# A recurrent stage of an eight-layer kernel: which engine forms the products

## The edit

In `dots`, the four products of the last query (kq 3) pass from GpSimd to VectorE, as its fourth product, issued after the take of unit 6 of the next chunk. In `combine_values`, GpSimd no longer takes part: VectorE forms the weighted values of steps 1 and 2 itself, each right before its sums, and step 3's product moves to after the output of step 1. The double buffers of the products and two semaphores go.

```diff
-    POOLS = (("kk", 1), ("kq", 0), ("kq", 1), ("kq", 3))
-    DVES = (("kk", 2), ("kk", 3), ("kq", 2))
+    POOLS = (("kk", 1), ("kq", 0), ("kq", 1))
+    DVES = (("kk", 2), ("kk", 3), ("kq", 2), ("kq", 3))
...
-        @block.gpsimd
-        def _(pool):
-            pool.wait_ge(coef_done, 1)
-            with pool.Fori(0, TPB // 2) as i:
-                for half in range(2):
-                    b = i * 2 + half
-                    for t, prod in ((1, prod1), (2, prod2)):
-                        pool.wait_ge(v_out, b * STEPS + (t + 3))
-                        pool.tensor_tensor(heads(prod[:, half, :, :]), heads(v[:, half, 0:t + 1, :]),
-                                           of_tile(b, t, t + 1), ALU.mult).then_inc(scaled, 1)
...
+                def weigh(t, prod):
+                    dve.wait_ge(v_out, b * STEPS + (t + 3))
+                    dve.tensor_tensor(heads(prod[:, :, :]), heads(v[:, half, 0:t + 1, :]), of_tile(b, t, t + 1),
+                                      ALU.mult).then_inc(scaled, 1)
+                    dve.wait_ge(scaled, b * 3 + t)
...
                 if not first:
                     add_output(b - 1, STEPS - 1)
-                dve.wait_ge(v_out, b * STEPS + (STEPS + 2))
-                dve.tensor_tensor(heads(prod3[:, :, :]), heads(v[:, half, :, :]), of_tile(b, 3, 4),
-                                  ALU.mult).then_inc(scaled3, 1)
-                dve.wait_ge(scaled, b * 2 + 1)
+                weigh(1, prod1)
                 room(1)
-                dve.tensor_tensor(mixed[:, 1, :], prod1[:, half, 0, :], prod1[:, half, 1, :], ALU.add).then_inc(mixed_done, 1)
+                dve.tensor_tensor(mixed[:, 1, :], prod1[:, 0, :], prod1[:, 1, :], ALU.add).then_inc(mixed_done, 1)
                 add_output(b, 0)
-                dve.wait_ge(scaled3, b + 1)
-                dve.tensor_tensor(prod3[:, 0:2, :], prod3[:, 0:2, :], prod3[:, 2:4, :], ALU.add).then_inc(summing, 1)
-                dve.wait_ge(scaled, b * 2 + 2)
-                dve.tensor_tensor(prod2[:, half, 0, :], prod2[:, half, 0, :], prod2[:, half, 1, :], ALU.add).then_inc(summing, 1)
+                weigh(2, prod2)
+                dve.tensor_tensor(prod2[:, 0, :], prod2[:, 0, :], prod2[:, 1, :], ALU.add).then_inc(summing, 1)
+                dve.wait_ge(summing, b * 2 + 1)
+                room(2)
+                dve.tensor_tensor(mixed[:, 0, :], prod2[:, 0, :], prod2[:, 2, :], ALU.add).then_inc(mixed_done, 1)
+                add_output(b, 1)
+                weigh(3, prod3)
+                dve.tensor_tensor(prod3[:, 0:2, :], prod3[:, 0:2, :], prod3[:, 2:4, :], ALU.add).then_inc(summing, 1)
                 dve.wait_ge(summing, b * 2 + 2)
-                room(2)
-                dve.tensor_tensor(mixed[:, 0, :], prod2[:, half, 0, :], prod2[:, half, 2, :], ALU.add).then_inc(mixed_done, 1)
-                add_output(b, 1)
                 room(3)
                 dve.tensor_tensor(mixed[:, 1, :], prod3[:, 0, :], prod3[:, 1, :], ALU.add).then_inc(mixed_done, 1)
                 add_output(b, 2)
```

More of the change, by code:

```diff
@@ L2042, in combine_values @@
         v = k.sb(f"{tag}_v", [P, 2, STEPS, FW])
-        prod1 = k.sb(f"{tag}_prod1", [P, 2, 2, FW])
-        prod2 = k.sb(f"{tag}_prod2", [P, 2, 3, FW])
+        prod1 = k.sb(f"{tag}_prod1", [P, 2, FW])
+        prod2 = k.sb(f"{tag}_prod2", [P, 3, FW])
         prod3 = k.sb(f"{tag}_prod3", [P, 4, FW])
@@ L2059, in combine_values @@
         chain = k.sem(f"{tag}_chain")
-        coef_done = k.sem(f"{tag}_coef_done")
         ht_set = k.sem(f"{tag}_ht_set")
@@ L2064, in combine_values @@
         scaled = k.sem(f"{tag}_scaled")
-        scaled3 = k.sem(f"{tag}_scaled3")
         summing = k.sem(f"{tag}_summing")
@@ L2208, in _ @@
                                                term[:, 0:s + 1, :, :], ALU.add))
-            dve.sem_inc(coef_done, 1)
             def add_output(b, t):
@@ L2243, in tile @@
                 add_output(b, 2)
-            dve.wait_ge(coef_done, 1)
             tile(0, 0, True)
```

## What the kernel has to compute

```python
qkvb = einsum('sbd,ed->sbe', h, W_qkvb)          # h: layer-normed x, 4 steps
q, k, v, beta = split(qkvb); beta = sigmoid(beta)
q = elu(q) + 1; k = elu(k) + 1; q /= sum(q); k /= sum(k)
def step(W, (k_t, v_t, q_t, b_t)):
    v_old = W @ k_t
    W = W + outer(b_t * (v_t - v_old), k_t)
    return W, W @ q_t
layer_out = outs / sqrt(64)
out = layer_norm(h + layer_out @ W_o.T) * ln_g + ln_b
```

## Where the time went without the edit

| what | value |
|---|---|
| time (median of 3) | 3477.67 us |
| profiled execution: its own time, its span | 3491.22 us, 3489.5 us |
| busy PE, DVE, ACT, POOL | 85%, 63%, 67%, 12% |
| products on GpSimd in dots, x64 | 173.0 us |
| products on GpSimd in the values part, x16 | 82.3 us |
| one chunk of dots (start of the GpSimd product of four, 2297.78 to 2314.12) | 16.34 us |
| TensorE idle ahead of the sums, on DVE's products | 39.5 us |
| one tile of the values part (start of GpSimd's product of two, 2633.18 to 2654.48) | 21.30 us |
| DVE adds of 1024 elements per partition: L2236 | 1.21 us |
| DVE product of 4096: L2227 | 4.41 us |

### One profiled run, no edit

The page is one execution under the profiler, slowest core; times in us unless marked ns, Lnnn a source line. Parts: engine busy times, 40 slices in busy tenths (PEclk is TensorE's granted clock), DMA queues, the critical chain, the costliest instruction groups (busy, mean ns, idle before and its releaser), DMA issues. The chain is left out here.

```text
span 3489.5 us, 54163 instructions
## 1 busy us (share of the span) xinstructions
PE 2953.6 (85%) x18300; PEld 1343.2 (38%) x18300; DVE 2203.5 (63%) x3764; ACT 2352.7 (67%) x3403; POOL 411.4 (12%) x245
## 2 busy tenths in 40 slices
PE   4888888899998498898899999787868656999997
PEld 2221223566665211111356666522236441111116
DVE  5777777677776777777767777677789862000004
ACT  5789987555454699999655544464624447999992
POOL 2000000000000400000000000065634320000002
PEclk8899999999999799999999999899979867999996
DMA  5433441000000634333100000000000004222210
GB/s 121 57 53 50 59 59 20 25 0 1 0 0 5 171 48 55 53 52 49 29 6 0 1 0 0 26 1 0 0 0 0 0 14 99 41 41 37 42 29 27
DMA packets 68365, 111.08 MB, mean 32 GB/s; under 512 B 10656, under 2 KB 22944, under 8 KB 67312
## 3 DMA queue, kind: packets, MB, share of 16 engines
q1 hardware_dynamic: 68176, 108.58, 18.4%
HBM read 80.85 MB, written 27.69 MB: 31 GB/s over the span
## 5 line engine op out<-in xcount | busy, mean ns | idle before, releaser
L1660 ACT ACTIVATE m_mix_hidden<-m_mix_up_ps 128x512 f32<-128x512 f32 x512 | 305.5, 597 | 294.5 <-PE m_mix_up_ps L1604 294.5
L935 ACT ACTIVATE b_direct_probs<-b_direct_s_ps 128x1024 f32<-128x1024 f32 x512 | 473.6, 1094 | 14.3 <-PE b_direct_o_ps L883 11.7
L1612 PE MATMUL m_mix_down_ps<-m_w,m_mix_hidden 128*128 128x128 f32 x4096 | 474.8, 276 | 0.0
L935 ACT ACTIVATE c_att_probs<-c_att_s_ps 128x1024 f32<-128x1024 f32 x512 | 470.3, 1219 | 5.9 <-PE c_att_o_ps L883 4.1
L1612 PEld LDWEIGHTS m_mix_down_ps<-m_w,m_mix_hidden 128*128 128x128 f32 x4096 | 467.2, 192 | 15.3 <-issue 15.3
L1604 PE MATMUL m_mix_up_ps<-m_mix_ZT,m_w 128*128 128x512 f32 x1024 | 470.5, 617 | 0.3 <-ACT m_mix_hidden L1660 0.3
L935 ACT ACTIVATE a_direct_probs<-a_direct_s_ps 128x1024 f32<-128x1024 f32 (+10 forms) x512 | 431.5, 939 | 56.1 <-DVE a_direct_s_ps L964 42.2
L964 DVE SCALAR_TENSOR_TENSOR a_direct_s_ps<-distance,slopes,a_direct_s_ps 128x512 f32<-128x512 f32 (+3 forms) x512 | 355.4, 732 | 121.8 <-PE a_direct_s_ps L863 119.1
L961 DVE TENSOR_TENSOR b_direct_s_ps<-b_direct_s_ps,distance 128x512 f32<-128x512 f32 x512 | 336.0, 695 | 141.1 <-PE b_direct_s_ps L863 140.8
L950 DVE COPY c_out_t<-c_att_o_ps 128x512 f32 x32 | 22.1, 692 | 465.4 <-PE c_att_o_ps L883 465.2
L883 PE MATMUL b_direct_o_ps<-b_direct_probs,v_cols 128*32 128x512 f32 x2048 | 274.4, 608 | 14.1 <-DVE b_out_t L950 13.1
(11 more groups left out here) (330 smaller groups left out, 3511.7 us busy)
## 6 DMA issues: line engine op xcount, KB each, us to landing
qk_parts<-b_qkv_parts SPq DMA_DIRECT2D x48, 256.0 KB, 3.1
qk_parts<-a_qkv_parts SPq DMA_DIRECT2D x24, 256.0 KB, 3.6
a_k_rows<-qk_parts SPq DMA_DIRECT2D x32, 192.0 KB
a_q_rows<-qk_parts SPq DMA_DIRECT2D x32, 192.0 KB
b_k_rows<-qk_parts SPq DMA_DIRECT2D x32, 192.0 KB
b_q_rows<-qk_parts SPq DMA_DIRECT2D x32, 192.0 KB
qk_parts<-c_split_parts SPq DMA_DIRECT2D x24, 256.0 KB, 3.0
c_k_rows<-qk_parts SPq DMA_DIRECT2D x32, 192.0 KB
```

What stands on the lines that cost most here:

```text
L935: act.activation(probs[:, J % 2, j, lo:hi], s_ps[:, slot(hg, n), lo:hi], ACT.Exp).then_inc(exped, 1)
L1612: last = pe.matmul(down_ps[:, t % 2, e, :], hidden[:, e * HALVES + h, t * P:(t + 1) * P], w["w2"][:, e * HALVES + h, :], start=(h == 0), s ...
L1660: act.activation(hidden[:, f, :], up_ps[:, f % UP_BANKS, :], ACT.Silu).then_inc(silu_done, 1)
```

## Forecast, written ahead of the run

TensorE was taken to set the pace in dots (about 14.0 of 16.34 us per chunk), plus waiting for VectorE's products. 3477.7 + 16 (dots) + 14 (values) = 3508 us, range 3490 to 3521.

## Timing with the edit

Slower: a run takes 1.3% more time than it did.

The changed kernel takes 3523.01 us (median of four runs, 3514.95 to 3526.26) against 3477.09 us beside it (four runs, 3474.34 to 3478.36): ratio 1.013, interval 1.0111 to 1.0148. It is slower by 45.9 us, on the forecast side, but 15 us above the forecast and 2 us outside its range.

A forecast was written before the change was run, and what follows sets the result against it.

The forecast's parts named there:

- VectorE and GpSimd exclude each other in these products.: In both parts, products of the two engines exclude each other; GpSimd's two stand back until VectorE's ends, then take 3.47 us.
- The product of the last query (kq 3) comes due when GpSimd has just begun that of the second (kq 1), and TensorE's last burst is late.: Dots: VectorE's fourth product lets kq 1 end, then needs some 2.3 us; TensorE's last burst comes about 3.7 us late.
- 14 chunks x 1.4 = +20 us, less about 4 us: +16 us: Dots: chunks grow to 17.7 us, +20 us in all, less about 4 us saved behind each block's last chunk.
- The values part trades 7.8 us of blocking for 5.7 us of products and 4.4 us of standing.: Values: hidden waits for outputs now show, so a tile takes about 23.3 us against 21.30, +14 us over 7.
- The other side at 3447 us, if VectorE got in first and the outputs came without standing.: Both parts: chunk 15.7 us, tile 19.0 us, together some 31 us less, 3447 us; chance of faster 0.12.

## Afterwards

### Why the direction was right and the size wrong

The forecast was +30 us, 3508 us, from 16 us in the dots part and 14 us in the values part; measured were +45.9 us. With the dots change alone the kernel took 28.1 us more, with the values change alone 18.1 us more. The cause in dots: VectorE's product for the last query stands until a product of GpSimd has ended, TensorE waits 3.18 to 3.48 us for it in each chunk, and ten of the twelve longer intervals ran at a clock of 0.83 to 0.91. The cause in values: with the blocking gone, VectorE comes to the output adds before TensorE's multiplies have ended, and stands 4.2 us per tile.

- **VectorE and GpSimd exclude each other in these products.** Right. In the changed kernel VectorE's product of 2048 elements per partition takes 3.44 us where GpSimd is in its pair, and 2.28 us when GpSimd's second product was moved behind it; that move alone brought the kernel from 3523.01 to 3496.68 us. The rows agree: the product, due at 2367.29, ends 2.15 us after GpSimd's pair has ended at 2368.58, which is close to its 2.28 us without GpSimd. Not all of VectorE's instructions stand so: the take (VectorE's completion of a unit) at 2366.68 runs beside GpSimd in 0.69 us, and the one at 2370.65, behind GpSimd's pair, in 0.68 us. The product reads two inputs in SBUF, the take one of its two in PSUM; whether that is what makes the difference was not shown.
- **The product of the last query (kq 3) comes due when GpSimd has just begun that of the second (kq 1), and TensorE's last burst is late.** Right: TensorE waits 3.38 us for it. At a clock of 1.00 this makes a chunk 17.48 us, against 17.7 forecast and 16.34 before.
- **"14 chunks x 1.4 = +20 us, less about 4 us: +16 us" for dots.** This step failed, twice over, and the errors pull apart. First, the lateness itself nets far less. Only 12 intervals between chunks are longer, at a clock of 1.00 by 1.14 us each (13.7 us). The first interval of each of the two blocks is shorter, 9.86 and 9.87 us with TensorE kept busy, against 13.31 and 13.86 us before, because GpSimd's product of four no longer stands ahead of VectorE's first: 7.4 us. The edges of the blocks are shorter too, where TensorE had waited 4.47 us twice for VectorE's products and now waits 0.62 and 0.73 us there. Second, the sum had no term for TensorE's clock. It fell behind the waits of 3.38 and 3.18 us, to 0.75 and 0.61 in the stretches that follow; the projections took 4.54 us for six matmuls instead of 2.84, and ten of the twelve chunks took 18.1 to 20.2 us. TensorE's same 1048 instructions of the part were busy for 254.5 us instead of 238.3. By these figures, and this is an estimate, the clock is about 16 of the 20.5 us that the part grew by in the profile, and the lateness about 4 us, where the forecast had 16. That the clock can be had back is shown: three unused matmuls per chunk, put into the wait, brought the part from 312.6 to 291.9 us at a clock of 0.99 and took 21.1 us off the kernel, although they are more work. That the forecast for dots came as near as it did is luck: it had too much for the lateness and nothing for the clock.
- **The values part trades 7.8 us of blocking for 5.7 us of products and 4.4 us of standing.** Right in kind and nearly in size: VectorE stood 3.48 us ahead of the last step's output and 0.71 us ahead of the first's, and a tile took 23.60 us against 23.3 forecast. The seven intervals between tiles grew by 13.8 us together, against 14 forecast, though unevenly: the first fell by 3.3 us, and two of the others took 25.3 us at a clock of 0.87. What the sum left out is the last tile with its outputs, which grew by 4.6 us, from 25.51 to 30.13 us, while its clock went from 0.93 to 0.83. That the standing is the cause is shown: with the values change alone, and each output add one place later, nothing but its place changed, a tile fell to 19.18 us, and the kernel went from 18.1 us above the one before to 12.8 us below it. The clock of six tiles went from 0.91 to 0.99 with it; its share in the gain was not measured apart.
- **The other side at 3447 us, if VectorE got in first and the outputs came without standing.** Neither happens in the change as made. Each half of it was produced by an edit. With the product of the second query later, chunks took 16.37 and 17.91 us in turn, not 15.7: TensorE still waited 2.22 us in the chunk at a clock of 1.00, and in every second chunk the clock dipped to 0.90 or 0.91. With the output adds later, a tile took 19.18 us against 19.0.

### What to carry to other kernels

Here VectorE made a product of 2048 elements per partition in 2.28 us where GpSimd took 4.55 us, and the two engines excluded each other. Moving GpSimd's products of the values part to VectorE removed the blocking (`mixed` 3 from 4.33 to 1.23 us, `mixed` 0 from 5.70 to 1.22), and what it had been hiding came out: the latency of a multiply that VectorE consumed one step too early (3.48 and 0.71 us of standing in a tile of 23.60), cured by consuming it one step later (19.18). So before such a move, look at what the blocking hides. Where a change puts one long wait in place of two short ones on TensorE, as here 3.38 us in place of 1.43 and 0.74, price it a second time at a lower clock: here, by the estimate above, the late product cost about 4 us net and the clock behind it about 16. Count the intervals of a pipeline that really repeat, and sum its first interval, its last and its edges by themselves.

### What the runs showed of the hardware

In these runs chunks with about the same sum of idle time on TensorE ran at different clocks, depending on the kernel and on how that time was divided. The kernel before waited 1.43 and 0.74 us in each chunk for VectorE's products and kept a clock of 1.00 in eleven chunks of twelve (0.90 in the other). With about the same sum as one wait of 2.22 us the clock dipped in every second chunk (0.90 and 0.91, with 1.00 between). With one wait of 3.18 to 3.48 us it fell in ten chunks of twelve (0.83 to 0.91), and held 1.00 in the two others. With that time filled by unused matmuls, up to a rest of 0.80 to 0.91 us, it held 1.00 in all twelve. These kernels differ in more than the wait, and why the clock fell after one wait and not after another of the same length stays open.

In the products of dots the exclusion was seen on both engines. VectorE's product of 2048 elements took 3.44 us when it came due 1.29 us before the end of GpSimd's pair, and 2.28 us without GpSimd. A GpSimd product of 512 that took 1.27 us alone took 2.73 us when VectorE's product of 1.74 us had begun 0.16 us ahead of it, and ended 1.15 us after that product (2359.02 and 2357.87).
